# Expert shares spread by DMA in ScalarE's queue, and the gate moved one step ahead

## The diff under test

Three things change together in `experts`.

1. `spread` and `pick_expert` are gone. ScalarE copies the transposed shares to SBUF and issues, in its own DMA queue, a store of 8x512 numbers to DRAM, and then two loads that repeat each expert's row of 2 KB on 64 partitions (1 MB in all). `weigh` multiplies from SBUF and waits for both loads.
2. The gate's chunk, the logits' transposes, the top two and the shares of group i+1 are done within the step of group i on all engines. Those of group 0 stand ahead of the first step.
3. The order within a step changes on TensorE, ScalarE and VectorE, and GpSimd's `scale` waits for `comb_in_ready`. The building of `pick_expert` in the stage ahead is taken out.

```diff
 # ScalarE
+        gate_and_shared(0, 0)
+        shared_parts(0, 0)
+        ratios(0)
         def step(i, r):
...
             relu(0)
...
             if more:
                 high(i + 1, 1 - s, 0)
                 high(i + 1, 1 - s, 1)
-            act.wait_ge(gap_ready, i + 1)
-            nc.scalar.activation(ratio[:, 0:nt], gap[:, 0:nt], ACT.Exp).then_inc(ratio_ready, 1)
+            act.wait_ge(comb_transposed, i + 1)
+            wait_unless_first(act, share_saved, 16 * i)
+            nc.scalar.activation(comb_T[:, 0:width], gate_bank[EXACT:EXACT + NE, 0:width], ACT.Copy
+                                 ).then_inc(comb_ready, 1)
+            nc.scalar.activation(hid_low[0:COMB, s, SH, 0:width], gate_bank[0:COMB, 0:width], ACT.Copy)
+            act.wait_ge(comb_ready, i + 1)
+            nc.scalar.dma_start(shares[s, :, 0:width], comb_T[:, 0:width]).then_inc(share_saved, 16)
             if more:
                 layernorm(i + 1, (r + 1) % 4, (2, 3))
-            act.wait_ge(comb_transposed, i + 1)
-            nc.scalar.activation(hid_low[0:COMB, s, SH, 0:width], gate_bank[0:COMB, 0:width], ACT.Copy
-                                 ).then_inc(comb_ready, 1)
+                high(i + 1, 1 - s, 2)
+            wait_unless_first(act, product_ready, HC * i)
+            act.wait_ge(share_saved, 16 * i + 16)
+            for e in range(2):
+                nc.scalar.dma_start(share[e * HALF:(e + 1) * HALF, :, 0:width],
+                                    shares[s].rearrange("(c e) n -> e c n", e=2)[e, :, 0:width].partition_broadcast(HALF)
+                                    ).then_inc(share_loaded, 16)
             if more:
-                high(i + 1, 1 - s, 2)
+                high(i + 1, 1 - s, 3)
             relu(1)
             hidden_high(0)
+            hidden_high(1)
             if more:
-                high(i + 1, 1 - s, 3)
+                gate_and_shared(i + 1, 1 - s)
             relu(2)
-            hidden_high(1)
+            if more:
+                ratios(i + 1)
             hidden_high(2)
+            if more:
+                shared_parts(i + 1, 1 - s)
             if next_group(z, i, 2):
                 layernorm(i + 2, (r + 2) % 4, (0, 1))
             relu(3)
             hidden_high(3)

 # VectorE
+        shared_rest(0, 0)
+        best_two(0, o)
+        shares_of(0, o)
...
             def weigh(c):
                 dve.wait_ge(relu_ready, HC * i + c + 1)
-                dve.wait_ge(weights_spread, HC * i + c + 1)
+                dve.wait_ge(share_loaded, 32 * i + 32)
                 wait_unless_first(dve, hid_low_ready, HC * i + c - 1)
                 nc.vector.tensor_tensor(product[:, c % 2, 0:width], relu_out[:, c, 0:width],
-                                        spread_bank[:, 0:width], ALU.mult).then_inc(product_ready, 1)
+                                        share[:, c, 0:width], ALU.mult).then_inc(product_ready, 1)
...
+            if more:
+                best_two(i + 1, so)
             if two_more:
                 shift(i + 2)
+            weigh(2)
+            if more:
+                shares_of(i + 1, so)
+            output(i - 1, (r - 1) % 4, 3)
+            if more:
+                shared_rest(i + 1, 1 - s)
             weigh(3)

 # TensorE
-            pe.wait_ge(y_low_ready, count_of(i, len(tiles)))
-            hidden(i, s, SH, gate_bank, gate_done)
             expert_chunk(i, s, 0)
-            (logits of group i to rows)
             transposes(0, 1)
+            (comb_in of group i transposed)
             output(i - 1, 1 - s, 0)
+            transposes(2, 3)
             output(i - 1, 1 - s, 1)
-            (comb_in of group i transposed)
-            transposes(2)
             expert_chunk(i, s, 1)
-            spread(i, s, 0)
             output(i - 1, 1 - s, 2)
-            transposes(3)
+            if more:
+                gate_and_shared(i + 1, 1 - s)
             expert_chunk(i, s, 2)
-            spread(i, s, 1)
+            if more:
+                logits_to_rows(i + 1)
             output(i - 1, 1 - s, 3)
-            spread(i, s, 2)
             expert_chunk(i, s, 3)
-            spread(i, s, 3)
-
+        gate_and_shared(0, 0)     # ahead of the first step
+        logits_to_rows(0)
```

More of the change, by code:

```diff
@@ L115, in gnn_moe_kernel @@
     zbuf = nc.dram_tensor("zbuf", [z.NG * z.GN, z.D], F32, kind="Internal").ap()
+    shares = nc.dram_tensor("shares", [2, z.NE, z.GN], F32, kind="Internal").ap()
     with ExitStack() as ctx:
@@ L134, in gnn_moe_kernel @@
         with ExitStack() as scope:
-            experts(nc, scope, z, t, bank, ident, bn2_rows, ring, ew, zbuf, out)
+            experts(nc, scope, z, t, bank, ident, bn2_rows, ring, ew, zbuf, shares, out)
 def scan_and_edges(nc, scope, z, t, bank, ident, node_affine, attn_rows, bn1, bias_rows, ring, gsum):
@@ L1085, in __init__ @@
         self.expert_no = sb("expert_no", [P, z.GT, z.NE])
-        self.pick_expert = sb("pick_expert", [P, z.HC, P], F32R)
 def combine_nodes(nc, scope, z, t, bank, ident, node_affine, attn_rows, bias_rows, bn2_rows, ring, ew, gsum, zbuf):
@@ L1108, in combine_nodes @@
     iota_i = sb("iota_i", [P, GT, NE], I32)
-    pick = [sb(f"pick{k}", [COMB, HC, P]) for k in range(2)]
-    no_weight = sb("no_weight", [P, HC * P])
     g2, b2 = sb("g2", [P, DC]), sb("b2", [P, DC])
@@ L1287, in _ @@
                                 base=-3 * NE, pattern=[[0, 1]], channel_multiplier=1).then_inc(tables, 1)
[L1288 to L1296, removed]
         nc.gpsimd.memset(square_sum[:], 0.0).then_inc(pool_summed, 1)
@@ L1422, in split_low @@
                 dve.wait_ge(e_loaded, 16 * LOADS)
-                dve.wait_ge(tables, 4)
+                dve.wait_ge(tables, 3)
                 nc.vector.tensor_scalar(w_out[:, SH, :], w_out[:, SH, :], w_out_scale[:, 0:1], None, ALU.mult
@@ L1439, in split_low @@
             if i == W_OUT + CH + 1:
-                nc.vector.tensor_scalar(ew.pick_expert[:].rearrange("p c m -> p (c m)"), no_weight[:], 0.0, None,
-                                        ALU.mult)
                 o.then(nc.vector.tensor_copy(ew.expert_no[:], iota_i[:]))
-                o.then(nc.vector.tensor_tensor(ew.pick_expert[0:COMB], pick[0][:], pick[1][:], ALU.add))
         nc.vector.memset(flags[:, :, :, 4:], 0.0)
@@ L1447, in _ @@
         nc.vector.memset(ones2[:], 1.0)
-        nc.vector.memset(no_weight[:], 0.0)
         nc.vector.memset(z_late[:, LATE - 1, z.LAST_T - 1, :], 0.0)
@@ L1560, in in_fours, with experts @@
         step(i, i % 4)
-def experts(nc, scope, z, t, bank, ident, bn2_rows, ring, ew, zbuf, out):
+def experts(nc, scope, z, t, bank, ident, bn2_rows, ring, ew, zbuf, shares, out):
     def sb(name, shape, dt=F32):
@@ L1573, in experts @@
     w_in_high, w_in_low, w_out_high, w_out_low = ew.w_in_high, ew.w_in_low, ew.w_out_high, ew.w_out_low
-    b_hidden, expert_no, pick_expert = ew.b_hidden, ew.expert_no, ew.pick_expert
+    b_hidden, expert_no = ew.b_hidden, ew.expert_no
+    EXACT = COMB
     assert NG % 4 == 0
@@ L1591, in experts @@
     y_high, y_low = sb("y_high", [P, 2, DC, GN], F32R), sb("y_low", [P, 2, DC, GN], F32R)
-    logits_T = sb("logits_T", [NE, GN])
+    of_expert = sb("of_expert", [EXACT + NE, GN])
+    logits_T, comb_T = of_expert[0:NE], of_expert[EXACT:EXACT + NE]
+    share = sb("share", [P, HC, GN])
     top, top_at = sb("top", [P, GT, 8]), sb("top_at", [P, GT, 8], U32)
@@ L1597, in experts @@
     chosen = [sb(f"chosen{k}", [P, GT, NE]) for k in range(2)]
-    comb = sb("comb", [P, GT, NE])
     comb_high = sb("comb_high", [P, GT, NE], F32R)
     comb_in = sb("comb_in", [P, GT, P])
+    comb = comb_in[:, :, EXACT:EXACT + NE]
     shared_relu = sb("shared_relu", [P, GN])
@@ L1617, in experts @@
               "comb_ready"))
-    hidden_done, relu_ready, weights_spread, product_ready, hid_high_ready, hid_low_ready = map(
-        sem, ("hidden_done", "hidden_relu_ready", "weights_spread", "product_ready",
-              "hid_high_ready", "hid_low_ready"))
+    share_saved, share_loaded = sem("share_saved"), sem("share_loaded")
+    hidden_done, relu_ready, product_ready, hid_high_ready, hid_low_ready = map(
+        sem, ("hidden_done", "hidden_relu_ready", "product_ready", "hid_high_ready", "hid_low_ready"))
     out_done, out_ready = sem("out_done"), sem("out_ready")
     t_bank, hid_bank, out_bank = bank[0:2], bank[2:4], bank[4:6]
-    gate_bank, spread_bank = bank[6], bank[7]
+    gate_bank = bank[6]
     logits_rows = gate_bank[:, 0:GT * NE].rearrange("p (t e) -> p t e", t=GT)
@@ L1708, in hidden_low @@
                                         hid_high[:, s, c, 0:width], ALU.subtract).then_inc(hid_low_ready, 1)
+            pool.wait_ge(comb_in_ready, i + 1)
             if next_group(z, i, 2):
@@ L1739, in high, with gate_and_shared, shared_parts, ratios @@
                                      ACT.Copy).then_inc(y_high_ready, 1)
+        def gate_and_shared(i, s):
+            width = sum(group_tiles(z, i))
```

(112 more changed lines are left out.)

## What the kernel has to compute

```python
x = x + z                                    # graph layer, with its batch norm
y = layernorm(x)                             # (10000, 512)
logits = y @ Wg + bg                         # (10000, 8)
weights, selected = top_k(logits, 2)
weights = softmax(weights)
comb = sum(one_hot(selected, 8) * weights)   # (10000, 8): the share of each expert, 0 for six of them
h = relu(y @ W1 + b1)                        # (10000, 8 experts, 64)
moe = sum_e(comb_e * (h_e @ W2_e + b2_e))
shared = relu(y @ Ws1 + bs1) @ Ws2 + bs2
out = x + moe + 0.5 * shared
```

## Where the time went without the edit

| | before |
|---|---|
| median of 3 runs | 1350.46 us |
| lowest, highest | 1346.73, 1350.79 us |
| the profiled execution's own time | 1343.55 us |
| its span | 1341.6 us |
| TensorE busy | 1201.0 us, 90% |
| VectorE busy | 911.1 us, 68% |
| ScalarE busy | 648.4 us, 48% |
| GpSimd busy | 626.3 us, 47% |
| mean granted clock of TensorE | 0.965 |

### Its profile

The page is one execution under the profiler, slowest core; times in us unless marked ns, Lnnn a source line. Parts: engine busy times, 40 slices in busy tenths (PEclk is TensorE's granted clock), DMA queues, the critical chain, the costliest instruction groups (busy, mean ns, idle before and its releaser), DMA issues. The chain is left out here.

```text
span 1341.6 us, 16634 instructions
## 1 busy us (share of the span) xinstructions
PE 1201.0 (90%) x5315; PEld 830.3 (62%) x5315; DVE 911.1 (68%) x2393; ACT 648.4 (48%) x1050; POOL 626.3 (47%) x509
## 2 busy tenths in 40 slices
PE   5978899999999968688854899999999999999998
PEld 1412477777788832122113788888888888888886
DVE  7576777767677627588868777776667777777632
ACT  3464656655566605577633444444444444444431
POOL 5798466767677532133243333343444333434310
PEclk9989999999999988899986999999999999999999
DMA  9999488877787649999823022223233222222111
GB/s 347 372 338 316 153 218 149 154 149 143 144 146 145 100 72 279 345 399 391 282 109 126 32 94 95 95 95 122 103 124 122 94 95 94 94 94 87 69 43 48
DMA packets 116222, 217.24 MB, mean 162 GB/s; under 512 B 14649, under 2 KB 19797, under 8 KB 116144
## 3 DMA queue, kind: packets, MB, share of 16 engines
q1 hardware_dynamic: 98224, 173.72, 37.0%
q0 software_dynamic: 17920, 42.61, 17.6%
HBM read 133.69 MB, written 82.62 MB: 161 GB/s over the span
## 5 line engine op out<-in xcount | busy, mean ns | idle before, releaser
L1707 POOL TENSOR_TENSOR hid_low<-work,hid_high 128x512 fp32r<-128x512 f32 (+1 forms) x80 | 108.0, 1350 | 365.8 <-ACT hid_high L1758 365.8
L468 POOL DMA_INDIRECT gsum<-arena,scatter_at x80 | 128.5, 1607 | 87.4 <-issue 87.4
L2009 PE MATMUL bank<-y_high,w_in_high 128*128 128x512 f32 (+1 forms) x400 | 160.2, 400 | 1.4 <-DVE y_low L1858 1.4
L2050 PE MATMUL bank<-w_out_high,hid_high 128*128 128x512 f32 (+1 forms) x395 | 157.5, 399 | 0.7 <-issue 0.7
L2009 PE MATMUL bank<-y_high,w_in_low 128*128 128x512 f32 (+1 forms) x400 | 156.9, 392 | 0.0
L2009 PE MATMUL bank<-y_low,w_in_high 128*128 128x512 f32 (+1 forms) x400 | 156.7, 392 | 0.0
L1008 PE MATMUL bank<-w_high,sum_high 128*128 128x512 f32 x320 | 125.4, 392 | 1.0 <-DVE w_low L826 1.0
L1008 PE MATMUL bank<-w_low,sum_high 128*128 128x512 f32 x320 | 125.6, 393 | 0.0
L1008 PE MATMUL bank<-w_high,sum_low 128*128 128x512 f32 x320 | 125.5, 392 | 0.0
L2050 PE MATMUL bank<-w_out_low,hid_high 128*128 128x512 f32 (+1 forms) x316 | 124.9, 395 | 0.0
L2050 PE MATMUL bank<-w_out_high,hid_low 128*128 128x512 f32 (+1 forms) x316 | 124.9, 395 | 0.0
(11 more groups left out here) (274 smaller groups left out, 2767.5 us busy)
## 6 DMA issues: line engine op xcount, KB each, us to landing
ring<-in_x SPq DMA_DIRECT2D x55, 1024.0 KB, 10.3
gsum<-zeros SPq DMA_DIRECT2D x20, 1056.0 KB, 13.7
sum_in<-gsum SPq DMA_DIRECT2D x19, 1056.0 KB, 8.6
out<-ring SPq DMA_DIRECT2D x19, 1024.0 KB, 4.3
ring<-zbuf SPq DMA_DIRECT2D x17, 1024.0 KB, 7.7
zbuf<-ring SPq DMA_DIRECT2D x15, 1024.0 KB, 6.7
dst_row<-in_dst SPq DMA_DIRECT2D x39, 128.0 KB, 4.3
zbuf<-z_late SPq DMA_DIRECT2D x2, 1024.0 KB, 11.9
```

The costliest lines, as they stand in the source:

```text
L468: nc.gpsimd.indirect_dma_start(gsum[:, :], bass.IndirectOffsetOnAxis(ap=scatter_at[:, j % 4, b:b + 1], axis=0), rows_out[:, j % 4, b, :], ...
L1707: nc.gpsimd.tensor_tensor(hid_low[:, s, c, 0:width], product[:, c % 2, 0:width], hid_high[:, s, c, 0:width], ALU.subtract).then_inc(hid_lo ...
L2009: last = nc.tensor.matmul(psum[:, 0:width], w[:, k, c * P:(c + 1) * P], m[:, s, k, 0:width], start=(k == 0 and m is y_high and w is w_in_h ...
L2050: last = nc.tensor.matmul(out_bank[tile % 2][0:n, :], m[:, s, k, at], w[:, k, :], start=(k == SH and m is hid_high), stop=(k == order[-1] ...
```

## Timing with the edit

Slower: a run takes 2.1% more time than it did.

| | before | after |
|---|---|---|
| median | 1349.35 us (4 runs) | 1375.13 us (4 runs) |
| lowest to highest | 1346.73 to 1350.79 us | 1373.64 to 1377.04 us |
| ratio of after to before, 95% interval | | 1.0208 (1.0187 to 1.0228) |
| span of the profiled execution | 1341.6 us | 1372.9 us |

The account below looks back on a forecast made before the run. The prediction took TensorE alone to bound the expert stage. From 1350.5 us it took 18 us for the dropped matmuls and added 3 us for the first step, giving about 1335 us, range 1328 to 1346 us.

Parts of the forecast that it names:

- TensorE sets the time, so only its instructions and gaps count.: Expert stage, steady stretch: TensorE busy all 50.00 us of a 50 us window, VectorE 34.78 us, ScalarE 22.41 us.
- Four matmuls of 0.23 us a group are worth 18 us.: TensorE in the expert stage: dropping four spread matmuls saves 0.93 us of a 30.57 us step, about 18 us over 20 groups.
- Moving the gate costs nothing on TensorE.: Expert steps: moving the gate and the transposes to another place adds no TensorE work.
- The first step pays 3 us.: Expert stage's first step: nothing ahead covers group 0's logits, nor the store and loads, costing 3 us.
- A load of 1 MB lands in 7.7 us, and the loads of the shares land 17 to 18 us after chunk 0 starts.: ScalarE's queue in a step: loads issued some 10 us after chunk 0 starts, landing at 17 to 18 us.
- Some 5 us are left for the logits.: Steady step: ScalarE needs products 0 and 1 before the next gate; TensorE wants logits at about 23 us, leaving 5 us.
- So the step stays at 29.6 us; VectorE and ScalarE have the room.: Steady expert step: stays free of TensorE gaps, near 29.6 us, as VectorE and ScalarE have room for the work.
- The way to slower.: ScalarE and VectorE block on store and loads; round trip 8 us longer makes TensorE wait, about 1390 us; slower 0.09.

## Afterwards

### Why the prediction was wrong

Forecast were 1335 us, by 18 us saved on TensorE and 3 us lost in the first step. Measured were 1375.13 us.

The main cause: each steady step became a loop of 32.8 us that TensorE is no part of, where TensorE's own work is 29.5 us. The loop goes from the issue of the shares' loads to the first product (12.3 us in one such step), through VectorE's program to the last product (15.5 us), and through ScalarE's to the next loads (5.0 us). The first part is long because 1 MB of shares, 1 MB of `x` and 1 MB of `z` are in the same DMA engines at once. Two numbers show it. With an eighth of the shares' bytes and all waits and issues in place the kernel took 1321.06 us, 54 us less than the change as made. With the full shares but a quarter of `x` and `z` it took 1329.8 us.

**TensorE sets the time, so only its instructions and gaps count.** Right for the kernel before, whose steady windows are full. It stopped being true with the change.

**Four matmuls of 0.23 us a group are worth 18 us.** Right. With the new order but the matmuls kept the steady step was 30.44 us, and with the matmuls gone and nothing to wait for it was 29.51 us, 0.93 us less. The whole kernels lie 18.1 us apart (1339.13 and 1321.06 us); that this is so close is in part luck, as one of them has a single run.

**Moving the gate costs nothing on TensorE.** Right, and better than that: the new order alone took 9.0 us off before (ratio 0.993, 0.9912 to 0.9948).

**The first step pays 3 us.** Right in sign and too small. From the stage's first layer norm to ScalarE's relu of the last chunk of group 0 it is 46.9 us in the kernel after (715.35 to 762.27), and 41.4 us in the one with the same order and the shares spread by TensorE (719.60 to 760.98). So the store and loads cost 5.5 us there. The stage's first and last steps together still took 3.3 us less than before, as they also have the new order and fewer matmuls.

**A load of 1 MB lands in 7.7 us, and the loads of the shares land 17 to 18 us after chunk 0 starts.** This step failed in the size of the load. They were issued 8.4 us after chunk 0 (1018.58 to 1027.02), earlier than thought, and their first product started at 20.7 us. The 7.7 us came from a kernel in which the loads of `x` and `z` met only each other. With three in flight the load landed in 11.6 us, and the first product came 12.3 us after the issue; with x and z cut to a quarter 7.5 us; with z moved out of the way 9.7 us.

**Some 5 us are left for the logits.** This failed too, for a term put at nothing. The gate's reader comes behind products 0 and 1, and the forecast named them but gave them no time. From the first product to the transposes of the logits it is 5.7 us. Had the first product started at 17.5 us, that would have ended at 23.2 us, where TensorE wants the logits at 23.8 us: an estimate from these rows leaves 0.6 us and not 5.

**So the step stays at 29.6 us; VectorE and ScalarE have the room.** This is the step that decided the outcome. It measured one deadline from the landing, and room by the share of busy time. It did not ask how the landing moves the next issue. ScalarE issues the next store and loads behind the last product, VectorE reaches the end of the last product 15.5 us after the start of the first, and 5.0 us later the next loads go out. The right sum is 12.3 + 15.5 + 5.0 = 32.8 us against TensorE's 29.5, although VectorE is busy for 35.6 us of 50 only. The run in which ScalarE took the gate ahead of the products tells loop and deadline apart: it brought the wait for the logits from 33.6 us to 1.6 us, and the kernel still took 1370.78 us, with TensorE waiting for the layer norm in its place.

**The way to slower.** It was named: blocked queues and late loads, with 1390 us if the round trip took 8 us longer. It took about 3 us longer than put, and because of the loop that was enough for 1375 us. Its price was worked out from the wait for the logits alone, which was not what set the step. Its chance of 0.09 was too low for a DMA whose time had been read from a row with less traffic.

What is shown and what is only argued: that the shares' bytes cost the time, that the loads of `x` and `z` beside them make them late, and that the order is innocent, each has a run of its own. The loop is shown by its sum in two kernels (32.77 and 30.36 us) and by the wait that only changed its place; no run shortened VectorE's or ScalarE's part of it by more than 0.6 us. Not all steps are alike. In three of 14 the loads took 7.4 to 7.7 us to the first product and the store ahead of them 5.0 to 5.1 us, which makes 12.5 to 12.9 us from the store against 14.4 us in a step whose loads take 12.3 us. Whether one load over all 128 partitions would land sooner than the two over 64 was not tried, nor whether VectorE could do later work in the 5.4 us that it sits idle ahead of the first product.

### What to carry to other kernels

When work on the bounding engine is replaced by a store and a load, the latency of the load has to be put into a loop, and not only against a deadline. Add up from one issue of the load to the next, through every in-order queue that it passes, and compare the sum with the bounding engine's step. Give every operation between the landing and the deadline its time as well. Take the load's time with all other transfers of that stretch in flight: ScalarE's own queue did not keep the shares apart from SyncE's loads here, with 0.99 of the DMA engines' time in use. And when such a change fails, look at the transfers that need not be there at that moment: with `z` alone loaded some 21 us earlier the kernel took 1335.17 us in place of 1375.13 us.

### What the runs showed of the hardware

- A megabyte of repeated 2 KB rows, loaded as two halves, took 7.4 us from issue to first use with nothing beside it, 7.5 us beside 0.5 MB of other loads, 9.7 us beside 1 MB and 12.3 us beside 2 MB.
- A store of 16 KB, which ScalarE then waited for, gave way to the next issue after 2.1 us where it went out 0.3 us ahead of the load of `x`; ScalarE had work of its own for these 2.1 us, so it may have landed sooner. It gave way after 4.9 us where it went out 1.2 us behind that load, and after 5.1 us where it went out 1.7 us behind it. So a small transfer waited for large ones of another queue.
- A product of two SBUF operands on VectorE took 1.78 us where GpSimd started its own 0.37 us ahead, and 0.68 us where GpSimd's came after it. This timeline is of GpSimd in the kernel after:

```profile
1040.75 1.61 POOL L1695 TENSOR_TENSOR hid_low<-work,hid_high 128x512 fp32r<-128x512 f32 x1 [11.71 <-ACT hid_high L1773]
```

Before the change that product read its shares from PSUM and took 673 ns at the mean; it is 925 ns after. The Trainium skill, in "SBUF — State Buffer", section "SBUF: two separate sides", says that a VectorE operation with two SBUF inputs and a GpSimd operation that reads SBUF lock each other out for a whole instruction. The trace agrees: the product ends at 1042.90, 0.54 us behind the end of GpSimd's at 1042.36, most of its own 0.69. With an eighth of the shares' bytes it went the other way: the product kept its 0.68 us, and two operations of GpSimd that had begun 0.38 us ahead of it took 4.08 us together, where one takes 1.3 us otherwise. The stall did not set the time: with `x` and `z` cut to a quarter it was there too, at 1.79 us, and TensorE had no wait in its steady steps.
